# The first x through four half buffers and four banks, and the value scales ahead of the second x's statistics

### What does this kernel compute?

```python
xn = layernorm(x)                                   # x: 4 x 2048 x 512
# linear attention with random features, 16 heads of 32, 64 features
q, k, v = split(xn @ w_qkv.T)
feature_map = lambda z: exp(z @ rf.T / 8 - norm(z))
q_, k_ = feature_map(q), feature_map(k)
kv  = einsum('bhnf,bhnd->bhfd', k_, v)
s   = einsum('bhnf,bhfd->bhnd', q_, kv) / (einsum('bhnf,bhf->bhn', q_, k_.sum(2)) + 1e-6)
s   = s @ w_out.T + b_out
# feed-forward with ternary weights
h   = layernorm(gelu(xn @ absmean(W_fc).T), ln_w, ln_b)
g   = silu(h @ absmean(W_proj).T)
out = x + s * g
```

### Which lines change?

The first x is loaded in four quarters with a semaphore each, and the key weights in two halves. Each quarter's statistics wait for its own load, and the scales of x are made before the largest key weight is looked for. The halves of the first x go into four buffers (in space that is used later by `qkT`) and are transposed into four PSUM banks; the fourth low half is made by VectorE and not by GpSimd. In the first tile, VectorE makes the value scales between the first two `split_low`, the second x's statistics come after the second one, and the low value weights come before the third; ScalarE normalises the second x after all four `split_high` and the random features.

```diff
+        xhl0 = at(KVQ, 2 * KD * TOK, F16).rearrange("p (s a n) -> p s a n", s=SUB, a=2)
+        headbank = [ps[7], ps[0], ps[5], ps[6]]
 ... SyncE
-            sp.dma_start(xln, x_v[0]).then_inc(x_in, 16)
+            for s in range(SUB):
+                sp.dma_start(xln[:, s, :], x_v[0][:, s, :]).then_inc(ld_x0[s], 16)
             sp.dma_start(ident32[:, :], c_ident).then_inc(ld_id, 16)
-            load_part(1)
+            for i in range(2):
+                sp.dma_start(region[1][:, i * RG // 2:(i + 1) * RG // 2]..., w_qkv[...]).then_inc(ld_key[i], 16)
 ... TensorE
-                transpose_x(0, s)
+                pe.wait_ge(ln_lo, s + 1)
+                t0 = headbank[s][:, :].bitcast(F16).rearrange("p (a n) -> p a n", n=P)
+                for a in range(2):
+                    for k in range(KD):
+                        i = nc.tensor.transpose(t0[:, a * KD + k, :], xhl0[:, s, a, k * P:(k + 1) * P], ident16[:, :])
+                i.then_inc(pe_t, 1)
 ... ScalarE
-                if s > 1:
-                    act.wait_ge(pe_t, s + 1)
-                A(xhl[:, s % 2, 0, :], xln[:, s, :], ACT.Copy).then_inc(ln_hi, 1)
+                A(xhl0[:, s, 0, :], xln[:, s, :], ACT.Copy).then_inc(ln_hi, 1)
 ... ScalarE, first_tile
-                    if g == 3:
-                        features_high()
-                    if g == 2:
-                        normalise(1, 0)
-                for s in range(1, SUB):
+                features_high()
+                for s in range(SUB):
                     normalise(1, s)
 ... GpSimd
-            for s in range(SUB):
+            for s in range(SUB - 1):
                 pool.wait_ge(ln_hi, s + 1)
-                if s > 1:
-                    pool.wait_ge(pe_t, s + 1)
-                g.tensor_tensor(xhl[:, s % 2, 1, :], xln[:, s, :], xhl[:, s % 2, 0, :], ALU.subtract)...
+                g.tensor_tensor(xhl0[:, s, 1, :], xln[:, s, :], xhl0[:, s, 0, :], ALU.subtract).then_inc(ln_lo, 1)
 ... VectorE, head
-            x_stats(0)
+            for s in range(SUB):
+                dve.wait_ge(ld_x0[s], 16)
+                v.bn_stats(bst[:, s, :], xln[:, s, :]).then_inc(ln_st, 1)
+            (bn_aggr and the sum with epsilon as in x_stats)
             then(v.tensor_copy(ident16[:, :], ident32[:, :]))
-            dve.wait_ge(ld[1], 16)
+            x_scales(0)
+            dve.wait_ge(ld_key[0], 16)
             absmax(mq[:, 0:1], region[1][:, 0:half])
-            x_scales(0)
+            dve.wait_ge(ld_key[1], 16)
             absmax(mq[:, 1:2], region[1][:, half:]).then_inc(v_max, 1)
             max_row(0, W_K, W_K + 1, ((0, 2),))
             key_scale()
-            xT_out(0, 0, 0)
-            xT_out(0, 0, 1)
-            xT_out(0, 0, 2)
-            xT_out(0, 0, 3)
+            head_out(0)                       # as xT_out, from headbank[s]
+            head_out(1)
+            dve.wait_ge(ln_hi, SUB)
+            dve.wait_ge(ln_lo, SUB - 1)
+            v.tensor_tensor(xhl0[:, 3, 1, :], xln[:, 3, :], xhl0[:, 3, 0, :], ALU.subtract).then_inc(ln_lo, 1)
+            head_out(2)
+            head_out(3)
             low_weights(0, 1, S_WK, 0)
+            low_weights(1, 1, S_WK, 1)
             dve.wait_ge(ld_small, 16 * 7)
-            then(v.tensor_copy(heads16[:, :], heads32))
             absmax(mq[:, 3:4], rfT)
             roots_of_sums(1, 2, 3).then_inc(v_max, 1)
-            low_weights(1, 1, S_WK, 1)
+            then(v.tensor_copy(heads16[:, :], heads32))
 ... VectorE, setup_tile(0): the new order
+                    max_row(1, W_V, W_RF + 1, ((0, 1), (1, 2)))
+                    dve.wait_ge(p_free, u + 2)
+                    split_low(u, h4, 0)
+                    value_scales()
+                    split_low(u, h4, 1)
+                    x_stats(1)
+                    square_low(h4, 0)
+                    low_weights(2, 2, S_WV)
+                    x_scales(1)
+                    split_low(u, h4, 2)
+                    square_low(h4, 1)
+                    split_low(u, h4, 3)
+                    square_low(h4, 2)
                     square_low(h4, KD - 1)
                     features_low()
```

More of the change, by code:

```diff
@@ L231, in build_program @@
         ld_id, ld_small, ld_rest, ld_pick = sem("ld_id"), sem("ld_small"), sem("ld_rest"), sem("ld_pick")
+        ld_x0, ld_key = [sem(f"ld_x0_{s}") for s in range(SUB)], [sem("ld_key0"), sem("ld_key1")]
         v_set = sem("v_set")
@@ L299, in load_part @@
                     "(k p) n -> p k n", p=P)).then_inc(ld[c], 16)
-            load_part(1)
+            for i in range(2):
+                sp.dma_start(region[1][:, i * RG // 2:(i + 1) * RG // 2].rearrange("p (k n) -> p k n", k=KD // 2),
+                             w_qkv[i * D // 2:(i + 1) * D // 2, D:2 * D].rearrange(
+                                 "(k p) n -> p k n", p=P)).then_inc(ld_key[i], 16)
             for dst, src in ((heads32, c_heads), (lnwb[:, 0, :], ln_w), (lnwb[:, 1, :], ln_b)):
@@ L1417, in _ @@
             rsqrt_x(0)
-            for s in range(SUB):
+            for s in range(SUB - 1):
                 pool.wait_ge(ln_hi, s + 1)
-                if s > 1:
-                    pool.wait_ge(pe_t, s + 1)
-                g.tensor_tensor(xhl[:, s % 2, 1, :], xln[:, s, :], xhl[:, s % 2, 0, :],
-                                ALU.subtract).then_inc(ln_lo, 1)
+                g.tensor_tensor(xhl0[:, s, 1, :], xln[:, s, :], xhl0[:, s, 0, :], ALU.subtract).then_inc(ln_lo, 1)
             def setup_tile(t):
@@ L1646, in x_stats @@
             def x_stats(m):
-                dve.wait_ge(x_in, 16 * m + 16)
+                dve.wait_ge(x_in, 16 * m)
                 for s in range(SUB):
@@ L1672, in _ @@
                 dve.sem_inc(ring, size)
+            dve.sem_inc(ld[1], 16)
             for event in (o_out, v_u, v_apl, pe_st, v_st, pe_nt, v_nt, xr_in):
                 dve.sem_inc(event, 1)
-            x_stats(0)
+            for s in range(SUB):
+                dve.wait_ge(ld_x0[s], 16)
+                v.bn_stats(bst[:, s, :], xln[:, s, :]).then_inc(ln_st, 1)
+            for s in range(SUB):
+                dve.wait_ge(ln_st, s + 1)
+                v.bn_aggr(mv[:, s, :], bst[:, s, :]).then_inc(ln_mv, 1)
+            dve.wait_ge(ln_mv, 4)
+            v.tensor_scalar(ve[:, :], mv[:, :, 1], LN_EPS, None, ALU.add).then_inc(ln_ve, 1)
             dve.wait_ge(ld_id, 16)
@@ L1685, in _, with head_out @@
             key_scale()
-            xT_out(0, 0, 0)
-            xT_out(0, 0, 1)
-            xT_out(0, 0, 2)
-            xT_out(0, 0, 3)
+            def head_out(s):
+                dve.wait_ge(pe_t, s + 1 + 2)
+                src = headbank[s][:, :].bitcast(F16).rearrange("p (a n) -> p a n", n=P)
+                dst = xT[:, 0:XS].rearrange("p (a n) -> p a n", n=TOK)[:, :, s * P:(s + 1) * P]
+                v.tensor_scalar(dst, src, 1.0, None, ALU.mult).then_inc(t_ev, 1)
+            head_out(0)
[5 more added lines that the diff above has]
+            head_out(3)
             low_weights(0, 1, S_WK, 0)
+            low_weights(1, 1, S_WK, 1)
             dve.wait_ge(ld_small, 16 * 7)
-            then(v.tensor_copy(heads16[:, :], heads32))
             absmax(mq[:, 3:4], rfT)
             roots_of_sums(1, 2, 3).then_inc(v_max, 1)
-            low_weights(1, 1, S_WK, 1)
+            then(v.tensor_copy(heads16[:, :], heads32))
             def features_low():
@@ L2179, in setup_tile @@
                     clear_kv()
[L2180 to L2197, removed]
+                    max_row(1, W_V, W_RF + 1, ((0, 1), (1, 2)))
[11 more added lines that the diff above has]
+                    square_low(h4, 2)
                     square_low(h4, KD - 1)
                     features_low()
+                else:
+                    x_stats(t + 1)
+                    later_head(t, u, h4)
                 sums_out(t)
```

### What does the profiler show before the change?

The page is one execution under the profiler, slowest core; times in us unless marked ns, Lnnn a source line. Parts: engine busy times, 40 slices in busy tenths (PEclk is TensorE's granted clock), DMA queues, the critical chain, the costliest instruction groups (busy, mean ns, idle before and its releaser), DMA issues. The chain is left out here.

```text
span 2017.8 us, 40148 instructions
## 1 busy us (share of the span) xinstructions
PE 1955.3 (97%) x13731; PEld 915.2 (45%) x13763; DVE 1511.6 (75%) x2783; ACT 1083.4 (54%) x1836; POOL 429.2 (21%) x423
## 2 busy tenths in 40 slices
PE   6998899999999999999999999999999999999997
PEld 3554334444465434444455534444445653344443
DVE  6876665788977676588887687558888768657889
ACT  6776554555555453456555453456565544345554
POOL 3331000022344100012244300002225430001221
PEclk9999999999999999999999999999999999999999
DMA  5211000011110000001111000001101100000112
GB/s 185 85 64 63 1 24 9 11 52 42 42 65 32 1 1 11 0 27 57 42 43 48 27 1 1 12 0 63 37 32 59 47 7 1 1 11 11 35 38 73
DMA packets 34460, 68.68 MB, mean 34 GB/s; under 512 B 3222, under 2 KB 3356, under 8 KB 33820
## 3 DMA queue, kind: packets, MB, share of 16 engines
q1 hardware_dynamic: 34332, 66.98, 10.0%
HBM read 50.19 MB, written 16.78 MB: 33 GB/s over the span
## 5 line engine op out<-in xcount | busy, mean ns | idle before, releaser
L889 ACT ACTIVATE arena<-bank 128x512 f32<-128x512 f32 (+1 forms) x600 | 346.1, 596 | 299.3 <-PE bank L421 273.6
L421 PE MATMUL bank<-wpj,arena 128*128 (+1 forms) x2016 | 479.5, 379 | 4.5 <-ACT xat L889 2.0
L421 PE MATMUL bank<-xT,wfc 128*128 (+1 forms) x2048 | 481.8, 379 | 0.0
L421 PE MATMUL bank<-xT,wqkv 128*128 128x512 f16 (+1 forms) x1536 | 353.9, 383 | 2.2 <-DVE xT L1666 1.6
L889 ACT ACTIVATE arena<-arena,wn 128x512 f16<-128x512 f32 x256 | 184.8, 722 | 290.9 <-PE bank L421 288.0
L421 PEld LDWEIGHTS bank<-wpj,arena 128*128 128x128 f16 x2048 | 195.9, 98 | 253.5 <-ACT xat L889 18.2
L421 PEld LDWEIGHTS bank<-xT,wfc 128*128 (+1 forms) x2048 | 199.0, 98 | 241.7 <-issue 4.0
L1905 DVE SCALAR_TENSOR_TENSOR arena<-arena,wn 128x512 f16<-128x512 f32 x255 | 207.7, 814 | 132.9 <-ACT arena L889 127.9
L421 PEld LDWEIGHTS bank<-xT,wqkv 128*128 128x128 f16 x1536 | 145.2, 99 | 196.7 <-issue 27.8
L1914 DVE TENSOR_TENSOR arena<-arena 128x512 f32<-128x512 f32 x239 | 212.4, 889 | 0.0
L1400 POOL TENSOR_TENSOR xat<-xat,S (+1 forms) x60 | 88.6, 1477 | 438.7 <-DVE xat L1959 438.7
(11 more groups left out here) (194 smaller groups left out, 2199.5 us busy)
## 6 DMA issues: line engine op xcount, KB each, us to landing
S<-in_L_attn_x SPq DMA_DIRECT2D x17, 1024.0 KB, 5.3
out<-xat SPq DMA_DIRECT2D x64, 256.0 KB, 2.1
kvb<-in_L_attn_x SPq DMA_DIRECT2D x62, 256.0 KB, 2.7
S<-in_L_ffn_W_proj SPq DMA_DIRECT2D x6, 1024.0 KB, 5.4
S<-in_L_attn_w_qkv SPq DMA_DIRECT2D x3, 1024.0 KB, 7.6
S<-in_L_ffn_W_fc SPq DMA_DIRECT2D x3, 1024.0 KB, 4.8
xat<-in_L_attn_w_out SPq DMA_DIRECT2D x1, 1024.0 KB, 11.9
xat<-in_L_ffn_W_fc SPq DMA_DIRECT2D x1, 1024.0 KB, 4.9
```

Of the source, the lines that this page charges most:

```text
L421: return nc.tensor.matmul(o, lhsT, rhs, start=start, stop=stop, skip_group_check=True, **kw)
L889: return nc.scalar.activation(o, i, f, **kw)
```

### How long did it take before?

| | |
|---|---|
| time, median of 3 runs | 2019.75 us (2018.78 to 2022.0) |
| the profiled execution's own time | 2019.62 us |
| its span | 2017.8 us |
| TensorE busy | 1955.3 us, 97% of the span |
| VectorE busy | 1511.6 us, 75% |
| ScalarE busy | 1083.4 us, 54% |
| GpSimd busy | 429.2 us, 21% |
| TensorE's granted clock, mean | 0.994 |

### Faster or slower?

Change in run time: +0.18%.

| | before | changed |
|---|---|---|
| median of 18 runs | 2019.57 us (2018.66 to 2022.0) | 2023.66 us (2021.82 to 2025.21) |
| ratio | 1 | 1.0018, 95% interval 1.0011 to 1.0025 |
| span of the profiled execution | 2017.8 us | 2021.5 us |

The kernel became slower by 4.1 us, and the interval leaves out 1. The whole difference arises in the first 45 us. These are the lines of the kernel before that it is read against, and that stand in no group of rows above: the last two key groups, the first eight matmuls of the value projections, and the square sums (the small matmuls of `heads` behind the first two value projections).

The account below looks back on a forecast made before the run. The prediction took TensorE, busy 97% of the span, as the bound. The 2.5 us gained at the start return as a gap before the value projections: sum 0, give or take 2 us, so 2019.4 us, between 2016.0 and 2022.2.

Parts of the forecast that it names:

- That TensorE sets the end, and only its first 45 us matter: Whole kernel: TensorE is busy 97% of the span, so only an earlier or denser TensorE in the first 45 us shortens it.
- The two small terms: Later than the first value projection: VectorE reaches the root chain perhaps 0.5 us earlier, ScalarE the exponentials about 1 us later.
- That the head gains 2.5 us: Start of the kernel, loading and transposing the first x: the first key group was estimated to start 2.5 us earlier.
- That a gap gives the head's gain back: First tile, before the first value projection: 6.9 us from the second low split, start near 35.1 us, returning the 2.5 us.
- That TensorE's pace falls behind the gap: After a gap of about 3 us: 0.39 us a matmul against 0.23, three groups of twelve, 5.8 us: 2025.5 us; slower 0.08.
- That earlier value scales are of use: First tile: the change brings the scales forward; the prediction gave this no size of its own.

### Why was the prediction wrong?

**The outcome and its main cause.** The change made the kernel 4.1 us slower (ratio 1.0018, interval 1.0011 to 1.0025); the forecast was no difference, 2019.4 us, and the measured 2023.66 us lies above the range given. The main cause is the new order in the first tile. VectorE's third low split (`split_low`, which reads a key projection out of its bank) frees the bank for the first value projection, and the change puts it behind the second x's statistics, a square that waits for GpSimd, and the low value weights. TensorE idles 5.75 us for it (before: one wait of 0.55 us), its granted clock falls, 0.67 over the next 7.7 us, and the 24 matmuls of the first two value projections take 7.85 us, where the 24 of the last two key groups took 5.35 in front of the gap. In the trace: 3.05 us gained in front of the gap, 5.20 lost in the gap, 2.50 lost behind it, together 4.65 us later. The square sums (small matmuls) behind the projections started at 45.03 us instead of 40.39, 4.64 us later. With the new order put alone into the kernel before, the gap was 5.74 us and the time 6.3 us longer (2026.22 against 2019.89).

**That TensorE sets the end, and only its first 45 us matter:** right. The delay of 4.64 us at the square sums was still 4.64 us at 170.72 us (175.36 in the changed kernel). There 12 matmuls behind an idle stretch that both kernels have took 5.08 us before and 4.52 after, so the next matmuls started 4.08 us later, near the 4.09 us between the medians. Part of that nearness is chance, since over the seven kernels these 12 matmuls took 3.99 to 5.19 us. The two small terms that the prediction saw behind the gap (VectorE's root chain 0.5 us earlier, ScalarE's exponentials 1 us later) came to nothing at TensorE: it was 4.64 us late both at 45 and at 170 us.

**That the head gains 2.5 us:** near. The first key group started 2.37 us earlier, the last two 3.05 us earlier, mostly since the first group's twelve matmuls took 4.23 us and not 4.69. That further gain is luck of one execution: with the same head the other four kernels took 4.32 to 4.87 us for them.

**That a gap gives the head's gain back:** right in kind, too small in size. The prediction counted 6.9 us of VectorE's work from the end of the second low split to the end of the third, and so a projection at 35.1 us; the terms that it names (2.4, 0.5, 0.69, 2.34 and 0.69) add up to 6.6. Measured were 9.2 us (27.99 to 37.20), and the projection started at 37.35. This is the step that failed first. The list named all the large operations of VectorE in that stretch, but it took for granted that their inputs would be ready. The low half of the first square waited 1.83 us for GpSimd, whose queue had the second x's reciprocal root ahead of that square's high half; the root waits for the very statistics that the change had moved ahead of it. With GpSimd's first two squares put ahead of its root the gap fell to 3.46 us and the time to 2020.47 us, 0.6 us over the kernel before (interval of the ratio 0.9993 to 1.0011).

About 0.8 us more went to slower operations. The low value weights took 2.70 us instead of 2.34, and the scales of x 0.58 us instead of 0.16, while a GpSimd square that takes 0.62 us elsewhere was recorded with 2.29 us. The 6.6 us named, the wait of 1.83 and these 0.8 make the 9.2 measured. The length of the low weights goes with who was first: they took 2.69 or 2.70 us in the three kernels where a GpSimd square was running as they began, and 2.34 or 2.35 in the four where none was, though there a square that began during them took 1.31 to 1.78 us. The Trainium skill, on the page SBUF — State Buffer, section "Who interferes with whom", says that a VectorE instruction with two inputs in SBUF and a GpSimd instruction that reads SBUF contend for a shared pair of ports, and that the order of issue decides which of them is blocked. The traces agree, with 2.70 against 2.35 us for the low weights; no run here separates the ports from other reasons, and the scales have one input, which that sentence does not cover.

**That TensorE's pace falls behind the gap:** the prediction named this as its strongest way to slower, with three groups of twelve matmuls at the slow pace (5.8 us, 2025.5 us in all), but left it out of its sum, which came to nothing gained or lost, and gave a slower outcome 8 chances in 100. It was the second failed step: the slow pace came, on about one group of twelve and not on three (a weight load every 0.43 us up to 42.42 us, at a granted clock of 0.50), and cost 2.5 us. With 20 useless matmuls in the gap the value projections started as late as without them (11.10 us behind the start of the last key groups), but the clock stayed at 1.00, their 24 matmuls took 5.34 us, and the kernel stood 1.35 us over the one before instead of 4.09. The same fall stood behind every other long gap that the runs put there: 24 matmuls took 7.04 us behind 2.67 us of idling, 7.03 us behind 3.46 us and 6.64 us behind 5.74 us, and 12 took 4.28 us instead of 2.75 behind 3.64 us. So the price was 1.3 to 2.5 us, and it did not grow with the gap; gaps of 5.74 and 5.75 us stand at its two ends. The Trainium skill, on the page TensorE: Matmul & The Clock Gate, section "What's actually happening", says that the array's clock is halved after idling and comes back with sustained work; the trace agrees, with 0.67 granted behind the gap and 1.00 where it was filled.

**That earlier value scales are of use:** they are, and more than the prediction saw. With the new head but the first tile's order as before, the kernel took 2021.6 us (ratio 1.0006, interval 0.9997 to 1.0015): VectorE waited 2.56 us for the second x, whose load landed 7.9 us after its issue, the largest value weight stood behind that wait, and TensorE idled 2.67 us. In the changed kernel, with the scales ahead of the second x, that gap is not there. The fault lies in what was then put between the second and the third low split. Moving the statistics behind the splits is no cure by itself: the gap fell to 0.78 us, but ScalarE then held the first value product back for 3.64 us, behind the normalisation of the second x, and the kernel took 2022.35 us (ratio 1.0011, interval 1.0002 to 1.002).

**What stays open:** whether an order exists that brings the head's gain through to the end. No run here was faster than the kernel before.

### What carries over to other kernels?

When an operation is moved in one engine's queue, follow every engine that waits for it: here GpSimd's fixed order turned "statistics ahead of the square" into a wait that no list of VectorE's durations shows. Price a gap in front of TensorE with its idle time and with the slow matmuls behind it, as one term of the sum: gaps of 2.67 to 5.75 us cost 1.3 to 2.5 us more here. An earlier start is worth only what the next input that did not move (here the second x) lets through.

### What did the runs show of the hardware?

- A gap as short as 2.67 us was followed by slow matmuls (24 in 7.04 us instead of 5.35, granted clock 0.76 over the 7.2 us behind it). Gaps of 0.78 and 1.43 us were not (5.34 us). Gaps of 5.74 and 5.75 us, in two kernels, were followed by 24 matmuls in 6.64 and 7.85 us.
- Work without use keeps the pace: 20 matmuls in the gap saved 2.5 us on the 24 behind it. The window of the kernel with the 2.67 us gap, behind that gap:

```profile
29.40:36.60 7.20, 7.20 (x27) 3.06 (x28) 3.55 (x14) 3.79 (x4) 1.80 (x3) 0.76 0.00 0
```

- The same 1024 KB load took 5.3 us when issued at 18.77 us, and 7.9 us when issued at 17.20 us (8.9 us in the changed kernel, issued at 17.12 us), with other loads on the queues: it landed no earlier for having been asked for earlier.
